# The mask of the windowed attention scores, added on the two 64-row halves of TensorE

### What is the reference?

```python
bk2, bv2 = look(bk), look(bv)           # the keys of the window before and of the own one: 64 keys
mask = (it < jb) | (it > jb + w) | (jb == -1)        # w = 32
sim = jnp.einsum('bhwie,bhwje->bhwij', bq, bk2) * 8.0   # 16 heads of 64
sim = jnp.where(mask, -jnp.finfo(sim.dtype).max, sim)
attn = jax.nn.softmax(sim, -1)
out = jnp.einsum('bhwij,bhwje->bhwie', attn, bv2)
```

### Which lines change?

The mask rows are kept once for each half of 64 partitions: since the mask repeats every 32 queries, 64 rows (32 for the special first window, 32 for the others) hold all of it. A selection matrix `pick` (64 rows x 128 queries, once per half) names the row of each query. The product for the even heads contracts over partitions 0 to 63, the one for the odd heads over partitions 64 to 127. Both still write 128 x 512 values into their bank. The selection matrix is loaded and cast to bf16 once, at the start of part B.

```diff
--- before.py
+++ after.py
@@ -55,11 +55,14 @@
     carry = np.tile(base ** (P / (WIN // 2)), 2)[:, None]
     i, c = np.arange(P)[:, None] % WIN, np.arange(2 * WIN)[None, :]
     ok = (i <= c) & (c <= i + WIN)
-    first = ok & ~((np.arange(P)[:, None] < WIN) & (c < WIN))
+    own = np.arange(P)[:, None] % (2 * WIN) >= WIN
+    first = ok & ~(own & (c < WIN))
     mask = np.stack([np.where(first, 0.0, NEG), np.where(ok, 0.0, NEG)], 1)
     ident = np.eye(P)
+    query, row = np.arange(P)[None, :], np.arange(P)[:, None] % (2 * WIN)
+    pick = np.where(query < WIN, row == query + WIN, row == query % WIN)
     f = lambda a: np.ascontiguousarray(a, dtype=np.float32)
-    return {"rot": f(rot), "carry": f(carry), "mask": f(mask), "ident": f(ident)}
+    return {"rot": f(rot), "carry": f(carry), "mask": f(mask), "ident": f(ident), "pick": f(pick)}
 
 
 END = DEPTH * NT
@@ -196,7 +199,7 @@
     m.ident, m.ident_bf = sb(ctx, "ident", [P, P]), sb(ctx, "ident_bf", [P, P], BF16)
     m.ones = sb(ctx, "ones", [P, P])
     m.carry = sb(ctx, "carry", [P, 1])
-    m.mask_bf = sb(ctx, "mask_bf", [P, 2, NP, 2 * WIN], BF16)
+    m.mask_bf, m.pick_bf = sb(ctx, "mask_bf", [P, 2, NP, 2 * WIN], BF16), sb(ctx, "pick_bf", [P, P], BF16)
 
     with ExitStack() as a:
         m.x_tok = sb(a, "x_tok", [P, NT, P])
@@ -500,6 +503,7 @@
 
     wait_part_a(w, s)
     e.dma_start(m.lnb[:, 0:4 * WIN], d["mask"].rearrange("p a b -> p (a b)")).then_inc(s["ld_mask"], 16)
+    e.dma_start(m.lnb[:, 4 * WIN:4 * WIN + P], d["pick"]).then_inc(s["ld_mask"], 16)
     load_rot(0)
     load_gains(0)
     load_w1(0)
@@ -1183,7 +1187,8 @@
         e.tensor_tensor(yb, yb, lb, ALU.mult).then_inc(s["att_norm"], 1)
 
     wait_part_a(w, s)
-    w.wait_ge(s["ld_mask"], 16)
+    w.wait_ge(s["ld_mask"], 32)
+    e.tensor_copy(m.pick_bf[:, :], m.lnb[:, 4 * WIN:4 * WIN + P]).then_inc(s["mask"], 1)
     e.tensor_copy(m.mask_bf[:, :, :, :], m.lnb[:, 0:4 * WIN].rearrange("p (a b) -> p a b", a=2).unsqueeze(2).to_broadcast(
         [P, 2, NP, 2 * WIN])).then_inc(s["mask"], 1)
     for u in range(FIRST, LAST):
@@ -1336,15 +1341,16 @@
         if u is None:
             return
         bank, kt = banks.two("score", u).rearrange("p a (b c) -> p a b c", c=2 * WIN), m.k_T[u % 2]
-        mk = m.mask_bf[:, 0 if u % NT == 0 else 1, :, :]
+        first = 0 if u % NT == 0 else 1
         w.wait_ge(s["qT_out0"], u + 1)
         w.wait_ge(s["qT_out1"], u + 1)
         w.wait_ge(s["kT_out0"], u + 1)
         w.wait_ge(s["kT_out1"], u + 1)
-        w.wait_ge(s["mask"], 1)
+        w.wait_ge(s["mask"], 2)
         banks.wait_free(w, "score", u)
         for par in range(2):
-            e.matmul(bank[:, par, :, :], m.ident_bf[:, :], mk, start=True, stop=False, skip_group_check=True)
+            r = slice(DH * par, DH * (par + 1))
+            e.matmul(bank[:, par, :, :], m.pick_bf[r, :], m.mask_bf[r, first, :, :], start=True, stop=False, skip_group_check=True)
         for p in range(NP):
             for par in range(2):
                 r = slice(DH * par, DH * (par + 1))
```

### What did one profiled run look like?

How to read it: one execution, slowest core, us unless ns; L and a number is a source line. 1 busy time by engine, 2 the same in 40 slices (tenths; PEclk the granted TensorE clock), 3 DMA queues, 4 the chain that set the end, 5 groups by cost and what they waited for, 6 DMA issues and landing times. The chain is left out here.

```text
span 2358.5 us, 82079 instructions
## 1 busy us (share of the span) xinstructions
PE 2149.5 (91%) x34457; PEld 1322.4 (56%) x34457; DVE 1979.4 (84%) x2381; ACT 1772.9 (75%) x4234; POOL 1308.7 (55%) x1084
## 2 busy tenths in 40 slices
PE   5999999999994689999999999999999999999985
PEld 2122222222221477777777777777777777777763
DVE  7999999999961778989888899797888899888863
ACT  3388888888884478878787788787878888777762
POOL 4211111111000688878887788787887888778740
PEclk8699999999997799999999999999999999999988
DMA  2322232322122133344334333433343333433321
GB/s 44 92 68 84 63 91 70 84 55 66 43 68 56 57 83 82 78 126 104 86 83 123 88 98 83 122 93 87 89 125 85 93 88 83 118 90 101 83 75 41
DMA packets 169014, 197.60 MB, mean 84 GB/s; under 512 B 87494, under 2 KB 107204, under 8 KB 168644
## 3 DMA queue, kind: packets, MB, share of 16 engines
q1 hardware_dynamic: 168388, 192.34, 31.4%
q10 hardware_dynamic: 256, 0.00, 0.0%
HBM read 57.83 MB, written 27.26 MB: 36 GB/s over the span
## 5 line engine op out<-in xcount | busy, mean ns | idle before, releaser
L980 DVE TENSOR_REDUCE mx<-S_ps 128x1 f32<-128x1024 f32 x512 | 601.4, 1218 | 25.5 <-PE S_ps L1260 19.6
L727 ACT ACTIVATE PT<-E_ps 128x512 f32<-128x512 f32 x1024 | 533.4, 603 | 101.8 <-PE E_ps L1269 99.3
L643 POOL TENSOR_TENSOR tc<-tc,ts 128x1024 f32<-128x1024 f32 x192 | 463.0, 2412 | 47.9 <-DVE ts L1042 47.7
L651 POOL TENSOR_TENSOR tc<-tc,rs 128x1024 f32<-128x1024 f32 x192 | 361.8, 1905 | 13.7
L1260 PE MATMUL S_ps<-KS,QS 48*128 48x512 bf16 x1024 | 321.3, 400 | 9.9 <-DVE mx L980 4.7
L1269 PE MATMUL E_ps<-QS,KS 64*128 64x512 bf16 x1024 | 317.5, 383 | 7.4 <-ACT PT L727 5.2
L797 ACT ACTIVATE pr<-B_ps,mxB 128x64 f32<-128x64 f32 x1536 | 323.8, 370 | 0.2 <-DVE mxB L1061 0.2
L585 POOL CAST w_cut_b<-w_raw_b 128x512 fp32r<-128x512 f32 (+1 forms) x48 | 27.6, 574 | 511.8 <-DMA w_raw_b<-in_Wqkv 380.5
L605 POOL TENSOR_TENSOR pr<-pr,mxB 128x1024 f32<-128x1024 f32 x96 | 183.9, 1915 | 192.1 <-DVE mxB L1075 192.1
L1306 PE MATMUL B_ps<-w_qkv,x_cut 128*128 128x512 f32 x576 | 264.2, 459 | 10.6 <-ACT q_T L767 4.6
L1277 PE MATMUL O_ps<-PT,va 128*32 128x512 f32 x2048 | 273.7, 606 | 0.0
(11 more groups left out here) (183 smaller groups left out, 4105.5 us busy)
## 6 DMA issues: line engine op xcount, KB each, us to landing
xy<-pc SPq DMA_DIRECT2D x768, 64.0 KB, 2.4
vs<-v SPq DMA_DIRECT2D x96, 384.0 KB, 3.7
Wqkv_cut<-w_cut_b SPq DMA_DIRECT2D x72, 256.0 KB, 2.4
w_qkv<-Wqkv_cut SPq DMA_DIRECT2D x36, 512.0 KB, 7.3
rot<-in_rot SPq DMA_DIRECT2D x96, 128.0 KB, 2.7
vs<-v SPq DMA_DIRECT2D x96, 128.0 KB, 3.8
w_raw_b<-in_Wqkv SPq DMA_DIRECT2D x36, 256.0 KB, 3.1
W_cut<-w_cut_b SPq DMA_DIRECT2D x24, 170.5 KB, 2.6
```

The source lines that it names most:

```text
L643: e.tensor_tensor(tc[:, :], tc[:, :], m.ts[i][:, :], ALU.add).then_inc(s[f"rot{n}"], 1)
L651: e.tensor_tensor(tc, tc, m.rs[u % 2][2][:, i * H:(i + 1) * H].unsqueeze(2).to_broadcast([P, H, DH]), ALU.mult).then_inc(s[f"{n}_scaled"], 1)
L727: e.activation(m.PT[n % NPT][:, :], turns.bank("probs", n)[:, :], ACT.Exp).then_inc(turns.sem("probs", n), 1)
L980: e.tensor_reduce(m.mx[h % 2][:, i, hf:hf + 1], m.S_ps[n % 2][:, :, :], AX.XY, ALU.max).then_inc(s["sc_max"], 1)
```

### How fast was the old version?

| | before |
|---|---|
| median of 3 runs | 2362.01 us (2360.0 to 2362.65) |
| span of the profiled execution | 2358.5 us |
| PE (TensorE matmul) busy | 2149.5 us, 91% |
| PEld (TensorE weight load) busy | 1322.4 us, 56% |
| DVE (VectorE) busy | 1979.4 us, 84% |
| ACT (ScalarE) busy | 1772.9 us, 75% |
| POOL (GpSimd) busy | 1308.7 us, 55% |

### Faster or slower?

New time over old: 0.9972, so close to no change.

| | before | after |
|---|---|---|
| median | 2358.61 us (20 runs, 2342.77 to 2367.19) | 2351.69 us (20 runs, 2344.24 to 2356.72) |
| span of the profiled execution | 2358.5 us | 2351.0 us |

The ratio of after to before is 0.9972, with a 95% interval from 0.9959 to 0.9984: the kernel became 0.28% faster, about 6.6 us (3.8 to 9.7 us). The forecast was 2346 us, about 16 us faster than before.

A forecast was written before the change was run, and what follows sets the result against it. The prediction took TensorE to bound part B (PE busy 236.50 of 250 us). 96 tiles x 0.21 us = 20 us, less about a fifth for waits, left 16 us: 2346 us, between 2338 and 2358 us.

The forecast's parts named there:

- The overlap: Part B's two mask products on different 64-row halves take one product's slot; scores start about 0.21 us earlier per tile.
- the term for what gets lost: About a fifth off the 20 us, for PE's waits ahead of the mask and longer waits in some steps; leaves 16 us.
- the stated range: Time of the whole kernel between 2338 and 2358 us, around the predicted 2346 us.
- No work is added: The change adds only one load and one small cast at the start of part B, off the path.
- TensorE bounds part B: In a 250 us stretch of part B PE is busy 236.50 us, so PE time removed should mostly come off the end.
- 17.0 us of idle time ahead of the mask: PE's wait ahead of part B's mask products for ScalarE's copies of k and v, a reason for the fifth subtracted.
- a way to the other side: No overlap, or new PE waits for transposed k or normalised weights; 0.1 us lost a step, 2372 us; chance of slower 0.06.
- likelier miss: More of the gain is swallowed and the time stays near 2358 us; chance of within 0.2% 0.09.

### Why was the prediction right in direction and too large in size?

**The overlap was right.** The prediction took from the neighbouring half-array products of part A that two products on different halves would start together. They do: the second starts 3 to 6 ns behind the first (medians of the four kinds of step) instead of 0.22 us, the mask products fell from 58.4 to 38.2 us of PE time, and with both products on the same half the pair took 0.60 us as before and the kernel was not faster (1.0013 of before, interval 0.9991 to 1.0034). The Trainium skill, "TensorE: Matmul & The Clock Gate", "Measured speedup vs the span model", reckons with about 4 ns for each further product of a group that runs side by side on the array; this trace agrees.

**The step that failed is the term for what gets lost.** The prediction subtracted about a fifth of 20 us, for waits ahead of the mask and for some steps in which PE would wait more. Measured are 6.6 us (0.9972, interval 0.9959 to 0.9984), so two thirds were lost, about 13 us. That is the main cause of the outcome: full overlap, worth 20 us, of which an exposed weight load takes 4.4 us and a wait for VectorE 3 us; about 6 us more are lost, for which waits for GpSimd are likely but not shown in full. The time still came out inside the stated range, since that range allowed for a gain that is swallowed whole. The three parts:

1. *A cost of the change itself that the sum left out: 4.4 us.* "No work is added" was wrong. The weights of a 64-row product were not loaded under the running 128-row product; the 128-row weights were. The gap ahead of the mask grew from 0.24 to 0.33 us and from 0.43 to 0.52 us in the two of four kinds of step in which the mask follows the MLP's products without a wait: 24 x (0.091 + 0.094) us. In the other two PE waits for ScalarE's copy of k there, which covers the load (0.79 and 0.80 us, 0.50 and 0.50 us). The same 0.09 us appeared with both products on one half, and when the halves were used for the odd tiles alone. It was gone when they were used for the even tiles alone (0.23 and 0.43 us), though those kernels too take the mask through the selection matrix: so it belongs to the 64 rows. The Trainium skill, "TensorEngine Tiling (Array Packing)", "Key Properties", says that changing the tiling mode drains the engine; this trace agrees in so far as the 64-row load waits until the 128-row product ahead is nearly done (the modelled end of that product lies 0.06 us behind the start of the mask product; with 128 rows it was 0.15 us). The Trainium skill, "TensorE: Matmul & The Clock Gate", "The mechanism", says that a weight load overlaps running matmuls only when the row groups differ, and also that a load into the background weight buffer is pulled ahead of them; the 64-row load here fits the first, and the 128-row one, which ran under another 128-row product, the second alone.

2. *A wait for VectorE ahead of the products with v: about 3 us.* In every fourth step the gap ahead of the first of them grew from 0.37 to 0.50 us (24 x 0.13 us). In 20 of 21 such steps that product started 0.15 us behind the end of VectorE's instruction that makes the MLP's hidden values out of the same PSUM banks, before and after. With both mask products on one half, and so not overlapped, the gap was 0.33 us and the start 0.18 us behind VectorE: nothing there became slower, PE only came earlier to something that did not.

3. *Waits for GpSimd at the transposes, and what is left: about 6 us, not measured as a sum.* That PE is busy for 95% of a stretch was read as "TensorE bounds part B". But waits shorter than a matmul's passage count as busy, and before the change already the mask started 0.15 us behind the end of ScalarE's copy of k in 37 of the 84 steps looked at. The profile's 17.0 us of idle time ahead of the mask, of which 15.1 us went to ScalarE's copies, hold only the part of such waits that sticks out. In a kernel with 48 of the 64 small products with v of each tile replaced by two large ones, whose steps are steadier, the loss adds up. There the shorter mask gave 0.82 us in four tiles; the exposed loads took 0.18, the wait for VectorE 0.12 and the waits for GpSimd's normalised q 0.30 us (in one kind of step the part from the first transpose to the next projection grew from 1.99 to 2.20 us), and the four steps together fell by 0.17 us. In the kernel as it is, these waits differ from step to step. PE started 0.06 us behind GpSimd at this place in 9 instead of 5 of the 21 steps of that kind, which agrees, but that such waits make up the last 6 us is not shown. With the interval of the measured time these are 3 to 9 us.

**PE's time at this place is worth less than its length.** With the mask left out of the odd or of the even tiles, 25 us of PE work went and 11 and 9 us were gained (intervals 5 to 17 and 2 to 16 us). With halves for odd or even tiles alone the gain was about 3 and 4.5 us of 10 each, neither clear of zero. No difference between odd and even tiles is seen within these errors.

**Two rivals were tried.** Stalls of PE's instruction stream, at every 256th instruction: those of over 0.5 us sum to 57.1 us before and 55.8 us after (860 to 2250 us). In the kernel with 184 instructions fewer per tile they sum to 21.5 and 23.6 us, and the gain was still 6 to 8 us, so this rival falls. The clock: the time lost to the lower clock averages 104.7 us before and 105.6 us after, which does not explain 13 us, but a few us are not excluded, since this average moves by 5 us between series of runs of the kernel before, and it was 3.3 us larger with the new mask in the kernel with fewer instructions. A relief of VectorE and ScalarE in the squares of q and k and their sums sped the kernel up by 31 us (ratio 0.9868), with 2 to 4 us of gain from the mask on top, uncertain by about 4 us. It did not bring the lost gain back, but it left the wait for VectorE's MLP product in place (0.37 and 0.50 us again), and GpSimd was not relieved in any run. So the shares of VectorE and GpSimd are read from the traces, from when PE starts behind them, and not tested by relieving them.

The prediction named a way to the other side, PE waiting for transposed k or for the normalised weights so that the kernel gets slower. Waits did take up most of the gain, but for VectorE's MLP product and, where it could be read, GpSimd's normalised q, and they stayed smaller than the gain. Its likelier miss, more of the gain swallowed, is what happened.

### What carries over to other kernels?

Two half-array products of this size side by side took the time of one, 0.21 us less than one after the other. Look at the weight load ahead of such a pair: here, for half the array, it was no longer hidden under a full-array product and cost 0.09 us. When an engine looks 95% busy, check with starts, not with busy time, whether it bounds the step: if a product starts at one and the same distance behind another engine's instruction in step after step (here 0.15 us in 20 of 21), it waits for that engine, even if no idle time is shown. Two thirds of the freed time were lost here; the exposed load and the wait for VectorE account for 7 of 13 us. A cheap test of what a place is worth is to leave its work out in some of the steps and see which part of it comes off the end.

### What did the runs show of the hardware that was not expected?

PE's stream stops at fixed places of the program. Of the 30 gaps of over 1 us between the starts of PE's weight loads and matmuls in the kernel before (860 to 2250 us), 26 lie at one and the same position of every 256 instructions. With those of 0.5 us and more there are 38, up to 3.6 us long, at 219 such places. PE goes on 1.42 us (median of the 38, 1.19 to 1.53 us) after the end of a packet of the instruction queue q8. That queue moved 271 packets of 16,384 bytes, and PE's 69,445 records make 256 for each. One of them in the kernel before, timeline of PE:

```profile
1257.59 0.22 PE L1369 MATMUL B_ps<-xy,v 64*64 64x32 f32 x1
1260.84 0.26 PE L1369 MATMUL B_ps<-xy,v 64*64 64x32 f32 x4 [3.03 <-issue]
```

and the stretches around it (start and end, length, busy time of PE, PEld, DVE, ACT and POOL, PE's granted clock, the DMA share and GB/s):

```profile
1258.00:1261.00 3.00, 0.17 (x12) 0.17 (x12) 3.00 (x4) 0.00 (x0) 2.95 (x2) 1.00 1.02 401
1261.00:1266.00 5.00, 5.00 (x86) 4.36 (x83) 0.46 (x1) 3.58 (x15) 3.54 (x3) 0.66 0.62 129
```

While PE stands, the DMA engines are full (share 1.02, 401 GB/s), and right behind it the granted clock is 0.66 on average, that is in part at the lower level of 1.2 GHz, for 3.4 us in this case. The instruction packets seem to queue behind the kernel's own transfers; that was not tested. All 11 falls of the clock between 860 and 2250 us in before, and 13 of 14 in after, begin during such a stall or within 2 us of its end. The time that the lower clock takes goes together with the length of an execution (correlation 0.85 over 99 executions of six kernels), where executions of one kernel differ by 20 us and more; that the stalls cause this spread was not tested.
